# In the last four states of a tower pass DVE multiplies all chunks by C, and softplus's subtraction moves ahead of Pool's B product

### Which function is being tuned?

```python
def _selective_scan(u, delta, A, Bm, Cm, D):
    deltaA = jnp.exp(delta[..., None] * A)
    dBu = delta[..., None] * Bm[:, :, None, :] * u[..., None]
    def comb(c1, c2):
        a1, b1 = c1
        a2, b2 = c2
        return (a2 * a1, a2 * b1 + b2)
    _, h = jax.lax.associative_scan(comb, (deltaA, dBu), axis=1)
    y = jnp.einsum('bldn,bln->bld', h, Cm)
    return y + u * D

def _mamba_block(x, ...):
    xz = x @ in_proj_w
    xr, res = jnp.split(xz, 2, axis=-1)
    ...                                   # causal convolution of 4 taps
    xr = jax.nn.silu(...)
    x_dbl = xr @ x_proj_w
    dt, Bm, Cm = jnp.split(x_dbl, [DT_RANK, DT_RANK + D_STATE], axis=-1)
    delta = jax.nn.softplus(dt @ dt_proj_w + dt_proj_b)
    y = _selective_scan(xr, delta, A, Bm, Cm, D)
    return y * jax.nn.silu(res) @ out_proj_w
```

### Which lines change?

In states 12 to 15 DVE's product with C covers three chunks and waits for the third scan too; ACT's copy of C, Pool's tail product and the separate tail sum are left out there, and TensorE's head sum covers three chunks. At state 12 Pool's softplus subtraction is issued before its B product. The waits count the tails that are left.

```diff
+        SHARED = NS - 4
+        def tails(i):
+            return SHARED * (i // NS) + min(i % NS + 1, SHARED)
...
                 for n in range(NS):
+                    if n == 12 and it + 1 < ITS:
+                        softplus_rest(it + 1)
                     if n + 2 < NS:
                         dbu_product(it, n + 2)
                     elif it + 1 < ITS:
                         dbu_product(it + 1, n + 2 - NS)
-                    if n == 12 and it + 1 < ITS:
-                        softplus_rest(it + 1)
                     if n == 13 and it + 1 < ITS:
                         xdt_product(it + 1)
-                    tail_product(it, n)
+                    if n < SHARED:
+                        tail_product(it, n)
...
-                    copy_c(it, n)
+                    if n < SHARED:
+                        copy_c(it, n)
...
                     if c == NC - 1 and i >= 2:
-                        dve.wait_ge(s("tail_ready"), i - 1)
+                        dve.wait_ge(s("tail_ready"), tails(i - 2))
+                    if c == NC - 1 and (n >= SHARED + 2 or n < 2 and it >= 1):
+                        dve.wait_ge(s("c_used"), i - 1)
                     v.tensor_tensor_scan(hs_slot(n)[:, c, :], ...).then_inc(scan_done, 1)
-                dve.wait_ge(s("c_copied"), i + 1)
                 if i >= 2:
                     dve.wait_ge(s("head_summed"), i - 1)
-                dve.wait_ge(scan_done, NC * i + NC - 1)
-                v.tensor_tensor(prod[:, n % 2, 0:NC - 1, :], hs_slot(n)[:, 0:NC - 1, :], ...)
+                if n < SHARED:
+                    dve.wait_ge(s("c_copied"), tails(i))
+                    dve.wait_ge(scan_done, NC * i + NC - 1)
+                    chunks = NC - 1
+                else:
+                    dve.wait_ge(s("c_spread"), i + 1)
+                    if n < SHARED + 2:
+                        dve.wait_ge(s("tail_summed"), tails(i - 2))
+                    dve.wait_ge(scan_done, NC * i + NC)
+                    chunks = NC
+                v.tensor_tensor(prod[:, n % 2, 0:chunks, :], hs_slot(n)[:, 0:chunks, :], ...)
...
             def gate(it):
-                dve.wait_ge(s("tail_summed"), NS * (it + 1))
+                dve.wait_ge(s("head_summed"), NS * (it + 1))
...
             def sum_head(it, n):
-                for c in range(NC - 1):
+                for c in range(NC - 1 if n < SHARED else NC):
...
                     sum_head(it, n)
-                    if n >= 1:
+                    if 1 <= n <= SHARED:
                         sum_tail(it, n - 1)
                 if it + 2 < ITS:
                     turn_for_tower(it + 2, 0)
-                sum_tail(it, NS - 1)
```

More of the change, by code:

```diff
@@ L442, in tail_product @@
                 i = NS * it + n
-                pool.wait_ge(s("c_copied"), i + 1)
-                if i >= 2:
-                    pool.wait_ge(s("tail_summed"), i - 1)
+                pool.wait_ge(s("c_copied"), tails(i))
+                if n >= 2:
+                    pool.wait_ge(s("tail_summed"), tails(i - 2))
+                elif it >= 1:
+                    pool.wait_ge(s("head_summed"), i - 1)
                 pool.wait_ge(scan_done, NC * (i + 1))
@@ L663, in copy_c @@
                 if i >= 2:
-                    act.wait_ge(s("tail_ready"), i - 1)
+                    act.wait_ge(s("tail_ready"), tails(i - 2))
                 act.wait_ge(s("c_spread"), i + 1)
@@ L1084, in unit @@
                     if c == NC - 1 and i >= 2:
-                        dve.wait_ge(s("tail_ready"), i - 1)
+                        dve.wait_ge(s("tail_ready"), tails(i - 2))
+                    if c == NC - 1 and (n >= SHARED + 2 or n < 2 and it >= 1):
+                        dve.wait_ge(s("c_used"), i - 1)
                     v.tensor_tensor_scan(hs_slot(n)[:, c, :], bank(decay_bank(n, c)), dbu_slot(i)[:, c, :], 0.0, ALU.mult, ALU.add).then_inc(scan_done, 1)
-                dve.wait_ge(s("c_copied"), i + 1)
                 if i >= 2:
                     dve.wait_ge(s("head_summed"), i - 1)
-                dve.wait_ge(scan_done, NC * i + NC - 1)
-                v.tensor_tensor(prod[:, n % 2, 0:NC - 1, :], hs_slot(n)[:, 0:NC - 1, :], ps[:, C_BANK:C_BANK + 1, :].to_broadcast([P, NC - 1, T]), ALU.mult).then_inc(s("c_used"), 1)
+                if n < SHARED:
[8 more added lines that the diff above has]
+                    chunks = NC
+                v.tensor_tensor(prod[:, n % 2, 0:chunks, :], hs_slot(n)[:, 0:chunks, :], ps[:, C_BANK:C_BANK + 1, :].to_broadcast([P, chunks, T]), ALU.mult).then_inc(s("c_used"), 1)
             def gate(it):
                 dve.wait_ge(s("zs_ready"), it + 1)
-                dve.wait_ge(s("tail_summed"), NS * (it + 1))
+                dve.wait_ge(s("head_summed"), NS * (it + 1))
                 if it >= 1:
@@ L1548, in sum_tail @@
             def sum_tail(it, n):
-                pe.wait_ge(s("tail_ready"), NS * it + n + 1)
-                mm(bank(NC - 1), ident[:, :], prod[:, n % 2, NC - 1, :], start=False, stop=n == NS - 1).then_inc(s("tail_summed"), 1)
+                pe.wait_ge(s("tail_ready"), tails(NS * it + n))
+                mm(bank(NC - 1), ident[:, :], prod[:, n % 2, NC - 1, :], start=False, stop=False).then_inc(s("tail_summed"), 1)
             def skip_term(it):
```

### What does the profiler show before the change?

How to read it: one execution, slowest core, us unless ns; L and a number is a source line. 1 busy time by engine, 2 the same in 40 slices (tenths; PEclk the granted TensorE clock), 3 DMA queues, 4 the chain that set the end, 5 groups by cost and what they waited for, 6 DMA issues and landing times. The chain is left out here.

```text
span 1642.0 us, 15187 instructions
## 1 busy us (share of the span) xinstructions
PE 1260.3 (77%) x4344; PEld 599.1 (36%) x4371; DVE 1310.0 (80%) x1435; ACT 965.8 (59%) x1581; POOL 1213.0 (74%) x701
## 2 busy tenths in 40 slices
PE   3577886877878687886655659998998989899464
PEld 1232433323333332433224524344444534454333
DVE  2388988888898888988978737789788778888567
ACT  3566675665657556674623467675575567556174
POOL 5479879797887969879847528698679669888241
PEclk8699999899998989989996669998999999899767
DMA  4302010120202002020014200000000000000001
GB/s 66 109 22 81 1 78 26 52 71 0 78 33 78 27 4 94 6 78 26 0 57 157 78 1 1 0 1 1 1 1 1 1 1 1 1 1 1 9 1 38
DMA packets 26318, 52.59 MB, mean 32 GB/s; under 512 B 14393, under 2 KB 20289, under 8 KB 21377
## 3 DMA queue, kind: packets, MB, share of 16 engines
q1 hardware_dynamic: 25472, 50.12, 8.9%
q0 software_dynamic: 768, 1.57, 0.5%
HBM read 49.85 MB, written 1.84 MB: 31 GB/s over the span
## 5 line engine op out<-in xcount | busy, mean ns | idle before, releaser
L659 ACT ACTIVATE ps<-delta,A_tok 128x512 f32<-128x512 f32 x384 | 257.4, 685 | 138.9 <-DVE decay L1086 87.9
L489 POOL TENSOR_TENSOR dbu<-xdt,decay 128x512 f32<-128x512 f32 x192 | 243.3, 1280 | 91.1 <-ACT decay L877 87.5
L439 POOL TENSOR_TENSOR dbu<-xdt,arena 128x1536 f32<-128x1536 f32 x86 | 303.8, 3533 | 0.1
L1545 PE MATMUL ps<-arena,ident 128*128 128x512 f32 x512 | 266.5, 646 | 10.0 <-DVE arena L1091 10.0
L1297 DVE TENSOR_TENSOR_SCAN hs<-ps,dbu 128x512 f32<-128x512 f32 x192 | 228.3, 1209 | 12.3 <-ACT ps L869 9.4
L877 ACT ACTIVATE decay<-ps,rmax 128x512 f32<-128x512 f32 x192 | 131.1, 683 | 116.7 <-PE ps L1673 110.0
L1086 DVE TENSOR_TENSOR_SCAN hs<-ps,dbu 128x512 f32<-128x512 f32 x129 | 148.6, 1203 | 19.2 <-ACT ps L659 12.0
L869 ACT ACTIVATE ps<-delta,A_mix 128x512 f32<-128x512 f32 x192 | 131.6, 686 | 54.5 <-DVE hs L1297 53.6
L1086 DVE TENSOR_TENSOR_SCAN decay<-ps,dbu 128x512 f32<-128x512 f32 x129 | 148.9, 1203 | 10.6 <-ACT ps L659 9.9
L1545 PEld LDWEIGHTS ps<-arena,ident 128*128 128x128 f32 x512 | 103.2, 205 | 122.7 <-issue 113.2
L439 POOL TENSOR_TENSOR decay<-xdt,arena 128x1536 f32<-128x1536 f32 x42 | 147.8, 3518 | 0.0
(11 more groups left out here) (261 smaller groups left out, 2932.8 us busy)
## 6 DMA issues: line engine op xcount, KB each, us to landing
arena<-b_scratch SPq DMA_DIRECT2D x32, 1024.0 KB, 4.8
xdt<-in_L_attn_W_in SPq DMA_DIRECT2D x3, 1536.0 KB, 6.7
decay<-in_L_attn_W_in SPq DMA_DIRECT2D x3, 1536.0 KB, 6.8
out<-h SPq DMA_DIRECT2D x4, 384.0 KB, 2.6
arena<-in_L_tok_in_proj_w SPq DMA_DIRECT2D x2, 576.0 KB, 6.5
zs<-in_L_ffn_w_in SPq DMA_DIRECT2D x1, 768.0 KB, 9.4
arena<-in_L_tok_out_proj_w SPq DMA_DIRECT2D x2, 288.0 KB, 4.0
decay<-in_L_attn_W_in SPq DMA_DIRECT2D x1, 576.0 KB, 4.1
```

Source lines behind the costliest of these rows:

```text
L439: g.tensor_tensor(dbu_slot(i), xdt_t, row.to_broadcast([P, NC, T]), ALU.mult).then_inc(s("dbu_done"), 1)
L489: g.tensor_tensor(dbu[:, u % 2, c, :], xdt_m[:, c, :], b_m[:, c, :], ALU.mult).then_inc(s("m_dbu_done"), 1)
L659: A(bank(decay_bank(n, c)), delta2[:, it % 2, c, :], ACT.Exp, scale=A_tok[:, it // SEQS, c, n:n + 1]).then_inc(s("decay_ready"), 1)
L1545: last = mm(bank(c), ident[:, :], prod[:, n % 2, c, :], start=False, stop=n == NS - 1)
```

### How fast was the old version?

| | us |
|---|---|
| median of 3 runs | 1643.29 |
| profiled execution | 1643.82 |
| its span | 1642.0 |
| DVE busy | 1310.0 (80%) |
| PE busy | 1260.3 (77%) |
| POOL busy | 1213.0 (74%) |
| ACT busy | 965.8 (59%) |

### Did it help?

About level: a run takes 0.44% more time than it did.

The changed kernel takes 1649.18 us (median of 6 runs, 1648.17 to 1650.43) against 1642.74 for the kernel before (6 runs): a ratio of 1.0044, 95% interval 1.0033 to 1.0054. It is slower by 6.4 us where 1635.5 was forecast. The profiled execution took 1648.18 us, its span is 1646.4.

The account below looks back on a forecast made before the run. DVE was taken to set the tower pass's pace, with Pool holding it up once per pass. Seven passes gain 9.8 us, the last pays about 2: 1643.3 - 7.8, about 1635.5 us, range 1629 to 1644.

Parts of the forecast that it names:

- the gain forecast for these passes: Tower passes with a next one: 4.3 us removed less 2.9 added, 1.4 net per pass, 9.8 in seven.
- 3.47 us of waiting: State 12: DVE's idle time until Pool's subtraction is done, claimed to go once the subtraction is issued first.
- a longer product: DVE's three-chunk product, four states per pass: 0.57 us more each, plus 0.6 per pass waiting for the scan before it.
- the gap of 0.46 ahead of state 0: DVE's small gap before state 0's scans, 0.46 us, expected to be covered because DVE comes later relative to ACT.
- The gate's gap of 0.38: DVE's 0.38 us gap before the gate, expected covered as its sums no longer hang on Pool's tail product.
- The time of 342.5 us: State 12: when the subtraction's input was said to be ready, while Pool issued a B product first.
- About 2 us were set: Last pass: no softplus behind it, so it only pays for the longer products, about 2 us.
- The way to the other side: Next pass's first states: gaps return as TensorE or ACT waits; 23 us paid, about 18 returned, about 1648; slower 0.10.

### Why was the prediction wrong?

**The main cause.** The change breaks even in the seven passes that prepare a next one, and loses in the last, which has no softplus behind it: with the last pass alone shared as before, the kernel stood at 1.0001 of the time before (0.9991 to 1.0010), where the whole change stood at 1.0044. Last pass, gate to gate: 78.1 us before, 82.2 after, 77.8 with its share for Pool restored. The break-even was the surprise: the gain forecast for these passes, 9.8 us, was eaten by softplus's addition on DVE, which did not run beside Pool's B product and took 4.35 us instead of 2.80. The forecast was 7.8 us faster and the kernel came out 6.4 slower; of these 14.2 us the two traces place about 10 in the passes ahead of the last and about 4 in the last pass and behind it.

**The step that failed: 3.47 us of waiting counted as a clean gain.** The prediction said that with the subtraction first "the wait of 3.47 us goes", and left the addition behind that wait at its old length. The wait for the subtraction went, as forecast. But the addition has both inputs in SBUF, and wherever a Pool operation was running beside it, it ended 1.61 to 1.62 us behind the end of that operation:

| kernel | Pool operation ends (us) | addition starts | shows | ends | behind Pool |
|---|---|---|---|---|---|
| before | 351.64, tail product | 350.46 | 2.80 | 353.26 | 1.62 |
| after | 348.37, B product | 345.63 | 4.35 | 349.98 | 1.61 |
| reordering alone | 348.58, B product | 345.23 | 4.96 | 350.19 | 1.61 |
| longer products alone | 359.45, B product | 356.09 | 4.97 | 361.06 | 1.61 |
| Pool held back until it is done | none | 345.29 | 1.75 | 347.04 | |

It works the other way round too: the B product that came while the addition ran took 4.94 us, and a tail product beside the softplus operation of state 11 took 2.62 instead of 1.27. The products with C, which read C from PSUM, are not touched: 1.75 us for 1536 elements beside a B product of 3.44. The sum should have taken the 2.80 us in the row apart, 1.18 of waiting for a tail product and 1.62 of work, and it should have asked which Pool operation would be in flight after the reordering: the B product of 3.43 us instead of the tail of 1.26. That the addition is 1.54 us longer is 11 us in seven passes, the whole of the forecast gain of 9.8. With one wait added to the changed kernel, which holds Pool's B product back until the addition is done, the addition took 1.75 us and the kernel came from 1.0044 to 1.0001 of the time before.

The Trainium skill, page "SBUF — State Buffer", section "Who interferes with whom", says that a DVE instruction with two SBUF inputs contends with a GpSimd instruction that reads SBUF, and that whoever starts first keeps the other out for its whole length. These traces agree, with 1.75 us alone against 2.80 to 4.97 beside Pool.

**The ledger of a pass**, start to start, after against before: state 12's scans to product +0.21, product to addition -2.99, addition to state 13 +1.54, the next two states +0.78 and +0.77, state 15 to state 0 +0.18, state 0 to gate -0.05. That is +0.44 us; a shorter wait for ACT at state 6 (1.83 to 1.43) gives 0.4 back. Six passes came to 593.6 us before and 593.9 after. The other terms were close: a longer product cost 0.77 us where about 0.72 was set, and the gap of 0.46 ahead of state 0 was indeed covered. The gate's gap of 0.38 stayed, as 0.34, since TensorE's last head sum took 4.43 us at a granted clock of 0.62 and ended 0.10 us before the gate. The time of 342.5 us that the prediction gives for the subtraction's input is right, but not from the rows that it names for it: it is the end of a DVE operation (340.76 and 1.75 us).

**The last pass was undersized.** About 2 us were set; gate to gate it cost 4.1, and what follows 1.8 more. From state 12's scans to state 15's product DVE is 3.12 us longer: three longer products at 0.77, 0.21 for the third scan at state 15, and 0.6 more at state 13, whose product now idles 0.72 us for the sum of the last tail, which stands in TensorE's order behind state 12's sums. From there to the gate it is 1.40 longer: 0.56 for the product itself and 0.84 for TensorE, which takes 4.54 us for the last six matmuls at a granted clock of 0.63, where the last eight of the kernel before took 3.70 at full clock; six like them take 2.74 at full clock. Earlier in the pass 0.43 are won. The output projection behind the gate still runs at a mean grant of 0.74 between 848.6 and 854.0, and DVE waits 3.61 us for it instead of 2.31.

**The way to the other side named the right time for the wrong reason.** It gave 1648 us by waits for TensorE or ACT in the next pass's first states; the wait there is unchanged after the change (1.35 and 1.34 us at state 2). That 1648 lies near the 1649.2 measured is luck. Such waits did come once the addition was freed. With Pool held back, 2.5 us were won from addition to gate in a pass. In two of six passes nothing of it came back at state 2, and they lasted 96.1 us, against 99.0 in the changed kernel. In the other four the output projection took 3.72 to 3.90 us instead of 2.22, at a granted clock of 0.56 to 0.59 instead of 1.00; about 1.5 us came back at state 2, and they lasted 98.4 to 99.1. So the kernel reached only 1640.79 us, against 1640.13 of the kernel before on the same chip.

**Neither half gains alone.** The reordering alone took 1643.1 us against 1640.1 of the kernel before on that chip. The addition then shows 4.96 us, the gate waits for Pool's last tail, and the passes come out even, at 593.5 us from the first to the seventh gate; 2.0 us were lost in the last pass, where a projection took 4.21 us at a granted clock of 0.50 instead of 2.22. The longer products alone took 1670.7, since Pool's next operation behind the subtraction is then a B product and no short tail.

What stays open: of the 1.8 us behind the tower 1.3 are the output projection, and the other 0.5 is less than this stretch varies among the six traces (792.8 to 797.7 us for the same work). Why the clock was lower in some stretches than in others like them is not shown. No run held Pool back and also kept the last pass shared as before.

### What carries over to other kernels?

A duration in a profile can hold a wait: where the same operation on the same shape shows 1.75 us once and 2.80 elsewhere, see what the other engine runs at that moment before the number goes into a sum. When a reordering removes a wait, ask which operation will be in flight when the released one starts, and hold that back if it has slack. A change that pays by covering a gap costs its full price in the last round, where the gap does not exist; there it can be left out.

### What did the runs show of the hardware?

- Here a DVE operation with two SBUF inputs and a Pool operation ran one after the other, and the one that waited shows the wait as its own busy time: 2.80, 4.35 or 4.97 us for 1.75 of work. DVE's busy share rose from 80% to 81%, and part of that is this wait.
- Holding Pool idle for 2.48 us in each of seven passes made the kernel about 7 us faster than the changed one: an engine held idle cost less than the operation that it would have held up.
- TensorE's granted clock, 1.00 (2.4 GHz) in most of the stretches looked at, was 0.50 (1.2 GHz) to 0.63 in some. That cost 1.5 to 2.0 us in an output projection of 12 matmuls (3.72 to 4.21 against 2.22) and 1.8 in a sum of six (4.54 against 2.74). The gap just before did not tell which: behind gaps of 1.28, 1.91 and 2.74 us projections ran slow, behind another of 1.91 at full clock, and behind gaps of 2.28 and 2.51 us sums of six took 4.54 and 2.74.
